# Two edits to a six-layer fp32 kernel: the variance per head in the chunk stage, and experts with W2 stationary and the gates on VectorE

**Profiler page.** The page is one execution under the profiler, slowest core; times in us unless marked ns, Lnnn a source line. Parts: engine busy times, 40 slices in busy tenths (PEclk is TensorE's granted clock), DMA queues, the critical chain, the costliest instruction groups (busy, mean ns, idle before and its releaser), DMA issues. The chain is left out here.

```text
span 1525.6 us, 30695 instructions
## 1 busy us (share of the span) xinstructions
PE 1330.3 (87%) x10890; PEld 1033.2 (68%) x10890; DVE 830.8 (54%) x2112; ACT 667.3 (44%) x1391; POOL 330.8 (22%) x334
## 2 busy tenths in 40 slices
PE   3784598588999996799999999999999987999997
PEld 3632455276999994466766676666677666899996
DVE  4636568666333335466666666666666656333333
ACT  2434243253444442255555555555555553344443
POOL 2235433032111110422222222222222202011110
PEclk9987689696999997699999999999999997999999
DMA  4000000000000000000000000000000000000001
GB/s 136 1 1 0 0 2 2 1 1 14 22 21 21 21 21 7 4 3 2 9 1 7 0 7 0 7 0 7 0 7 0 3 1 15 15 21 21 21 21 35
DMA packets 14127, 18.10 MB, mean 12 GB/s; under 512 B 2032, under 2 KB 8560, under 8 KB 13936
## 3 DMA queue, kind: packets, MB, share of 16 engines
q1 hardware_dynamic: 14064, 17.27, 3.8%
HBM read 16.22 MB, written 1.05 MB: 11 GB/s over the span
## 5 line engine op out<-in xcount | busy, mean ns | idle before, releaser
L1188 ACT ACTIVATE layer_prob<-layer_score,layer_neg_max 128x1024 f32<-128x1024 f32 (+7 forms) x256 | 189.3, 742 | 279.2 <-DVE layer_neg_max L1248 162.8
L1456 ACT ACTIVATE layer_hidden<-layer_up,layer_weights 128x512 f32<-128x512 f32 x272 | 185.6, 688 | 241.4 <-PE layer_up L1395 241.1
L1538 DVE SCALAR_TENSOR_TENSOR layer_acc<-layer_down,layer_gates,layer_acc 128x128 f32<-128x128 f32 x512 | 144.2, 344 | 257.9 <-PE layer_down L1401 257.9
L1401 PEld LDWEIGHTS layer_down<-layer_weights,layer_hidden 128*128 128x128 f32 x2176 | 266.4, 193 | 19.2 <-issue 7.5
L1401 PE MATMUL layer_down<-layer_weights,layer_hidden 128*128 128x128 f32 x2176 | 268.1, 277 | 7.1 <-DVE layer_acc L1523 6.7
L1097 PE MATMUL layer_turned<-ident,layer_prob 128*128 128x128 f32 x1152 | 177.1, 281 | 19.5 <-ACT layer_probT L1170 18.6
L1034 POOL TENSOR_TENSOR layer_by_sin<-layer_by_sin,rope 128x512 f32<-128x512 f32 x64 | 81.4, 1272 | 468.4 <-DVE layer_by_sin L1232 468.4
L1097 PEld LDWEIGHTS layer_turned<-ident,layer_prob 128*128 128x128 f32 x1152 | 125.6, 141 | 81.1 <-issue 34.1
L1165 DVE COPY layer_probT<-layer_turned 128x384 f32<-128x384 f32 (+1 forms) x192 | 93.3, 486 | 159.0 <-PE layer_turned L1097 158.0
L1115 PE MATMUL layer_out<-layer_probT,layer_v 128*64 128x128 f32 x2304 | 154.0, 278 | 12.1 <-ACT layer_probT L1170 7.8
L1078 PE MATMUL layer_score<-layer_k,layer_q 64*128 64x512 f32 (+3 forms) x768 | 162.0, 527 | 1.9 <-ACT layer_prob L1188 1.9
(11 more groups left out here) (205 smaller groups left out, 1894.5 us busy)
## 6 DMA issues: line engine op xcount, KB each, us to landing
layer_weights<-in_experts SPq DMA_DIRECT2D x34, 257.0 KB, 2.7
rope<-in_rope SPq DMA_DIRECT2D x1, 2048.0 KB, 8.2
layer_w_in<-in_attn_in SPq DMA_DIRECT2D x8, 128.0 KB, 2.0
out<-x SPq DMA_DIRECT2D x1, 1024.0 KB, 5.1
layer_w_in<-in_attn_in SPq DMA_DIRECT2D x8, 64.0 KB, 1.7
layer_w_out<-in_attn_out SPq DMA_DIRECT2D x8, 64.0 KB, 1.7
maa_w<-in_maa_w SPq DMA_DIRECT2D x1, 320.0 KB, 7.8
mix_w<-in_mix_w SPq DMA_DIRECT2D x1, 320.0 KB, 7.8
```

Source lines behind the costliest of these rows:

```text
L1188: act.activation(prob[:, n % NPROB, head, 0:P * (i + 1)], score[:, at:at + P * (i + 1)], ACT.Exp, bias=neg_max[:, n, head:head + 1], accum ...
L1401: mm = pe.matmul(down[:, k % 2, P * j:P * j + P], hidden[:, k % 2, m, P * j:P * j + P], weights[:, parity, W2 + P * m:W2 + P * m + P], sta ...
L1456: act.activation(hidden[:, k % 2, m, :], up[:, k % 2, m, :], ACT.Gelu, bias=weights[:, parity, m:m + 1]).then_inc(gelu_done, 1)
L1538: add = dve.scalar_tensor_tensor(out=acc[:, t, :], in0=down[:, k % 2, P * j:P * j + P], scalar=gates[:, bass.ds(i * 2 + (1 + c // NC), 1), t],
```

**Starting point.**

| what | before |
| --- | --- |
| median of 3 runs | 1526.69 us |
| profiled execution, its own time | 1527.39 us |
| span of its profile | 1525.6 us |
| mean granted TensorE clock | 0.933 |
| PE busy | 1330.3 us (87%) |
| DVE busy | 830.8 us (54%) |
| ACT busy | 667.3 us (44%) |
| POOL busy | 330.8 us (22%) |
| PE, products with W2 (L1401) | 268.1 us busy, both expert stages |
| PE, three products with W1 (L1393 to L1395) | 119.3 + 107.3 + 107.8 us busy |

**Computes.**

```python
yg = y.reshape(Bn * Tn, Hh, Kk)
mu = jnp.mean(yg, axis=-1, keepdims=True)
var = jnp.var(yg, axis=-1, keepdims=True)
yn = ((yg - mu) * jax.lax.rsqrt(var + eps)).reshape(Bn * Tn, Dn) * ln_w + ln_b
...
return y * g @ W_o.T
```

```python
def _expert_stack(x, W1, b1, W2, b2):
    h = jax.nn.gelu(jnp.einsum('btd,edf->ebtf', x, W1) + b1[:, None, None, :], approximate=False)
    return jnp.einsum('ebtf,efd->ebtd', h, W2) + b2[:, None, None, :]
...
weights = jax.nn.softmax(x @ gW + gb, axis=-1)
topv, topi = jax.lax.top_k(weights, TOP_K)
gated = (jax.nn.one_hot(topi, E_ROUTER, dtype=weights.dtype) * topv[..., None]).sum(axis=-2)
router_out = _expert_stack(x, rW1, rb1, rW2, rb2)
router_enc = jnp.einsum('ebtd,bte->btd', router_out, gated)
return shared_enc + router_enc + x
```

**Patch.** Chunk stage: the variance is computed once per head (16 columns for each of 4 tiles in place of 128), root and reciprocal run on 64 columns instead of 512, ScalarE widens the result to 8 channels, and TensorE turns it back; the gate reads it from PSUM. Two of the first query spreads go from GpSimd to VectorE.

Expert stages: W2 is the stationary operand and the hidden activations move, 512 tokens at a time; a unit is one half of the hidden layer for one chunk (8 units per expert). The results of all experts add up in PSUM. Hidden activations are multiplied by the gate on VectorE before the product, with the gates as rows broadcast over the partitions (they go through DRAM, one 1 MB broadcast load per routed expert). Seven of eight units are split in a high part (ScalarE) and a low part (VectorE) and take three fp32r products; the eighth takes one plain fp32 product. GpSimd now splits W1 and W2 together, 512 wide. The product with W2 follows the one with W1 by 6 units. At the end the sum is turned by TensorE.

```diff
 # chunk stage
+                    for j in range(TPC):
+                        mm = pe.matmul(moment[:, H * j:H * j + H], square[:, P * j:P * j + P], s.head_mean[:, ::K],
+                                       start=True, stop=True)
+                    mm.then_inc(var_done, 1)
...
+                    act.activation(std[:, :], moment[:, 0:TPC * H], ACT.Sqrt, bias=eps[:, :]).then_inc(std_done, 1)
+                    act.wait_ge(inverted, c + 1)
+                    act.activation(free(rstd_wide[:, :, :]).rearrange("p (h k) -> p h k", k=K),
+                                   rstd[:, :].unsqueeze(2).to_broadcast([P, TPC * H, K]), ACT.Copy).then_inc(widened, 1)
...
-                for j in pieces:
-                    dve.reciprocal(rstd[:, P * j:P * j + P], std[:, P * j:P * j + P]).then_inc(inverted, 1)
...
+                    dve.reciprocal(rstd[:, :], std[:, :]).then_inc(inverted, 1)
 # expert stage
+    GATE_LAG, HI_LAG, LO_LAG, DOWN_LAG = 1, 2, 3, 6
+    RING, WIDE = 4, 8
+    TURN_AT = 12
...
+            def next_w(e, parity):
+
+                sp.wait_ge(gelu_done, e * UNITS - UNITS)
+                sp.wait_ge(down_done, e * UNITS - UNITS)
+                sp.wait_ge(w_step, e * 2 - 2)
+                load_w(e, parity)
...
-            load(0, 0)
-            load(1, 1)
-            with sp.Fori(0, (E - 3) // 2) as i:
-                sp.wait_ge(down_done, i * 8 + 4)
-                sp.wait_ge(w_loaded[0], i * 16 + 16)
-                load(i * 2 + 2, 0)
...
+            def split(e, at, parity):
+
+                w = raw[:, parity, 2:ROW]
+                pool.wait_ge(w_loaded[parity], (e - parity) * 8 + 16)
+                if not known(e) or e >= 2:
+                    pool.wait_ge(down_done, at - UNITS)
+                pool.tensor_tensor(w_hi[:, parity, :], w, zeros[:, :], ALU.add).then_inc(w_step, 1)
+                pool.wait_ge(w_step, e * 2 + 1)
+                pool.tensor_tensor(w_lo[:, parity, :], w, w_hi[:, parity, :].bitcast(F32), ALU.subtract).then_inc(w_step, 1)
...
+            def go_up(e, at, u, parity):
+                k, cols = u // 2, slice(W1 + P * (u % 2), W1 + P * (u % 2) + P)
+                if u == 0:
+                    pe.wait_ge(w_step, e * 2 + 2)
...
+            def go_down(e, at, u, parity):
...
+                    pe.matmul(acc[:, k, :], raw[:, parity, 2 + cols.start:2 + cols.stop], h_whole[:, parity, :], start=False,
+                              stop=True, skip_group_check=True).then_inc(down_done, 1)
+                    return
+                pe.wait_ge(lo_done, e * (UNITS - 1) + (u + 1))
...
+                pe.matmul(acc[:, k, :], w_hi[:, parity, cols], h_hi[:, u, :], start=first, stop=False, skip_group_check=True)
+                pe.matmul(acc[:, k, :], w_hi[:, parity, cols], h_lo[:, u, :], start=False, stop=False, skip_group_check=True)
+                pe.matmul(acc[:, k, :], w_lo[:, parity, cols], h_hi[:, u, :], start=False, stop=(u % 2 == 1),
+                          skip_group_check=True).then_inc(down_done, 1)
...
+            def expert(e, at, parity):
+                for u in range(UNITS):
+                    if known(at) and at + u == TURN_AT:
+                        turn_gates()
+                    go_up(e, at, u, parity)
+                    if known(at) and at + u == TURN_AT + 2 * RING:
+                        add_bias()
+                    of, v = lagging(e, u, DOWN_LAG)
+                    if v is not None:
+                        go_down(of, at if u >= DOWN_LAG else at - UNITS, v, parity if u >= DOWN_LAG else 1 - parity)
...
 # VectorE, in the order of its units: gate one unit, take the low part of another, and in the first units the comparisons
+                        if at + u < 10:
+                            compare(COMPARISONS[3 * (at + u):3 * (at + u) + 3])
+                        if at + u == 10:
+                            choose()
```

More of the change, by code:

```diff
@@ L712, in _ @@
                     pool.wait_ge(rest_done, 2 * (t - 1))
[L713 to L716, removed]
+                spread_q(pool, t, BWD).then_inc(q_spread[BWD], 1)
+                if t >= BY_DVE:
+                    spread_q(pool, t, FWD).then_inc(q_spread[FWD], 1)
+                if t == 0:
+                    pool.memset(eps[:, :], EPS).then_inc(zeroed, 1)
+                    pool.memset(v_per_head[:, :, :], 0.0).then_inc(zeroed, 1)
+                    pool.wait_ge(zeroed, 2)
                 if t >= 2:
@@ L1301, in expert_ffn_phase @@
     S = E - R
-    W1, W2 = 2, 2 + F
+    W1, W2 = 0, F
     ROW = 2 + 2 * F
+    UNITS = 2 * NC
+    GATE_LAG, HI_LAG, LO_LAG, DOWN_LAG = 1, 2, 3, 6
+    RING, WIDE = 4, 8
+    TURN_AT = 12
+    WHOLE = UNITS - 1
+    UNROLLED = 3
+    COMPARISONS = [(e, later) for e in range(R) for later in (False, True) if (e < R - 1 if later else e > 0)]
+    PAIRS = (E - UNROLLED - 2) // 2
     with ExitStack() as ctx:
@@ new lines, in expert_ffn_phase, with known, all_experts @@
+        gated_done, whole_done = sem("gated_done"), sem("whole_done")
+        ADDED = 6 + NC
+        block = ctx.enter_context(nc.Block())
+        logits = up[:, RING - 1, 0:NT * R].rearrange("p (t e) -> p t e", e=R)
+        ALL = E * UNITS
+        def known(number):
+            return isinstance(number, int)
+        def all_experts(eng, expert):
+            for e in range(UNROLLED):
+                expert(e, e * UNITS, e % 2)
+            with eng.Fori(0, PAIRS) as i:
+                expert(i * 2 + UNROLLED, i * (2 * UNITS) + UNROLLED * UNITS, 1)
+                expert(i * 2 + (UNROLLED + 1), i * (2 * UNITS) + (UNROLLED + 1) * UNITS, 0)
+            for e in (E - 2, E - 1):
+                expert(e, e * UNITS, e % 2)
@@ L1337, in _, with shared, wait_gated, lagging @@
+        def shared(e):
+            return known(e) and e < S
+        def wait_gated(eng, e, at, u):
+            if shared(e):
+                eng.wait_ge(gelu_done, at + (u + 1))
+            else:
+                eng.wait_ge(gated_done, at + (u + 1 - S * UNITS))
+        def lagging(e, u, lag):
+            if u >= lag:
+                return e, u - lag
+            return (e - 1, u - lag + UNITS) if not known(e) or e > 0 else (None, None)
         @block.sync
         def _(sp):
-            def load(e, parity):
-                sp.dma_start(weights[:, parity, :], d["experts"][bass.ds(e, 1), :, :].rearrange("a p w -> p (a w)"))\
+            def load_w(e, parity):
+                sp.dma_start(raw[:, parity, :], d["experts"][bass.ds(e, 1), :, :].rearrange("a p w -> p (a w)"))\
@@ new lines, in _ @@
+            load_w(0, 0)
+            load_w(1, 1)
+            next_w(2, 0)
+            sp.wait_ge(turned_copied, NC)
+            sp.dma_start(gate_rows, gatesT[0:E, :]).then_inc(g_loaded[0], 16)
+            sp.wait_ge(g_loaded[0], 16)
+            load_g(2, 0)
+            load_g(3, 1)
+            next_w(3, 1)
+            with sp.Fori(0, PAIRS) as i:
+                for step in range(2):
+                    next_w(i * 2 + (4 + step), step)
+                    next_g(i * 2 + (4 + step), step)
@@ L1356, in _ @@
+            next_w(E - 1, 0)
+            next_g(E - 1, 0)
         @block.gpsimd
         def _(pool):
[L1358 to L1363, removed]
             pool.memset(zeros[:, :], 0.0).then_inc(zeroed, 1)
@@ L1366, in _ @@
             pool.wait_ge(zeroed, 1)
-            pool.wait_ge(w_loaded[0], 16)
-            split(0, 0)
             pool.memset(gates[:, 0:S, :], 1.0).then_inc(zeroed, 1)
+            pool.memset(beats[:, :, :, :], 0.0).then_inc(zeroed, 1)
             pool.memset(gatesT[:, :], 0.0).then_inc(zeroed, 1)
[L1371 to L1378, removed]
@@ L1383, in _ @@
+            all_experts(pool, split)
         @block.tensor
@@ L1387, in _ @@
             mm.then_inc(logits_done, 1)
[L1389 to L1396, removed]
@@ L1398, in down_chunk @@
-            def down_chunk(k, parity):
-                for j in range(TPC):
[L1400 to L1422, removed]
-                    turn = pe.transpose(side[0:E, g % 2, P * j:P * j + P], gates[:, :, TPC * g + j], s.ident[:, :])
-                turn.then_inc(turned_done, 1)
-            for g in range(NC):
-                if g < 2:
-                    pe.wait_ge(turned_copied, NC - 1 + g)
-                else:
-                    pe.wait_ge(bias_added, g - 1)
-                for j in range(TPC):
-                    at = 512 * g + P * j
-                    mm = pe.matmul(side[:, g % 2, P * j:P * j + P], gatesT[:, at:at + P], s.expert_b2[:, :],
-                                   start=True, stop=True)
-                mm.then_inc(bias_done, 1)
@@ new lines, in turn_gates, with add_bias @@
+            def turn_gates():
+                pe.wait_ge(gate_step, ADDED + 2)
+                pe.wait_ge(zeroed, 4)
+                for g in range(NC):
+                    pe.wait_ge(gelu_done, TURN_AT - RING + g + 1)
+                    for j in range(TPC):
```

(124 more changed lines are left out.)

214 lines of the change are left out of this document (91 added, 123 removed).

**Outcome.** New time over old: 1.0683, so slower.

| what | before | after |
| --- | --- | --- |
| median of 4 runs each | 1525.04 us | 1629.41 us |
| ratio, 95% interval | | 1.0683 (1.0634 to 1.0732) |
| span of the profile | 1525.6 us | 1625.1 us |
| PE busy | 1330.3 us | 1328.8 us |
| stage by stage, us: start and first FFN | 64.8 | 65.2 |

The stages are cut where VectorE starts the statistics of the next layernorm. The chunk stage gave 13.5 us, each expert stage lost 55.5 and 57.4 us, and the stages without an edit stayed. TensorE is as busy as before (1330.3 and 1328.8 us) in a span 99.5 us longer.

What follows compares the result with a forecast made beforehand. The prediction took TensorE to bound the expert stages, with weights now coming late. It summed 1526.7 + 42 (expert waits less saved work) + 6 (start and end) - 11 (chunk stage), about 1563, and predicted 1560 us, range 1535 to 1582.

Steps and rivals of the forecast that it cites:

- weights that come late: Expert stages: an expert's load waits for the last W2 product of the expert two before; load, passes and handovers some 5.6 us.
- Six products with W1 at 0.23 us, and the same pace for the new ones; an expert is 11.3 us of TensorE work: Expert stages: 45 fp32r products, 10.4 us, and one plain fp32 product, 0.9 us, make 11.3 us, 1.4 us less per expert.
- ScalarE and VectorE keep up: Expert stages: ScalarE's Gelus and roundings take 9.7 us per expert, so it keeps up with TensorE, VectorE about as well.
- TensorE waits about 2.8 us per expert: Expert stages: twelve products, 2.8 us, stand against some 5.6 us of load, GpSimd passes and handovers, leaving a 2.8 us wait.
- so an expert takes 14.1 us instead of 12.7: Expert stages: 11.3 us of work plus the 2.8 us wait; for 15 experts in two stages +42 us.
- Start and end add some 3 us net per stage: Expert stages: comparisons, ranking pass and splits at the start and the turned sum at the end add +6 us in all.
- The chunk stage gives 11 us: Chunk stage: the reciprocals, 14.0 us of VectorE, nearly go, but the chain gets two more links: -11 us.
- The other side: Expert stages: loads and splits hide behind TensorE's work, all gains stay, near 1475 us; chance of faster 0.12.

**Why the prediction was right about the direction and wrong about the size.**

The forecast was slower, 1560 us (1535 to 1582); measured were 1629.4 us. The cause that was named, weights that come late, is the right one; but the forecast loss was 36 us and the measured one 104, and the largest part that was missed is the clock behind each wait.

**The main cause: the weights of an expert come too late, and TensorE stands still and then runs at half clock.** In the change the load of an expert waits for the last W2 product of the expert two before; that product now trails the one with W1 by six of an expert's eight units (a unit is one half of the hidden layer for 512 tokens), so only 12 products are left to cover the load and GpSimd's two passes that split the weights. In the trace of the changed kernel this shows in both expert stages as 15 waits of 3.5 us in the mean (52.6 and 52.3 us), each ended by GpSimd's second pass, and as 103 and 116 products that lie 0.43 us apart instead of 0.23 us behind them: 149 us in all. Shown by undoing it: with a third weight buffer and the same arithmetic in the same order on TensorE the waits are gone, and of the slow products only those at the start of the stages are left (12 and 15); an expert took 11.1 us instead of 16.4 and the two expert stages together 465.7 us instead of 620.5. That kernel took 1501.2 us instead of 1629.4, and 1481.3 us once TensorE's code was moved so that the softmax stage was as before.

Point by point:

- "Six products with W1 at 0.23 us, and the same pace for the new ones; an expert is 11.3 us of TensorE work": right. Without waits an expert takes 11.1 us, and before it was 12.7. The edit's gain is real, and larger than forecast: 17 experts at 1.6 us in two stages, 54 us, where the forecast took 15 at 1.4.
- "ScalarE and VectorE keep up": right in the result, and tighter than said for VectorE. Without the waits it was busy 19.70 of 20 us while TensorE was busy all 20.
- "TensorE waits about 2.8 us per expert": mis-sized. The mean wait is 3.5 us, 21 us more over 30 experts. The load took the forecast 2.7 us from issue to landing; at one boundary of the second stage (1424 to 1432 us) the passes took 1.36 and 1.42 us, not 1.27, the load was issued 0.3 us after the product that frees the buffer had ended, and the twelve products covered 2.6 us, not 2.8. With the handovers the path took 6.2 us where 5.6 had been forecast. The 1.27 us were read from GpSimd's work in the softmax stage, another stage.
- **The step that failed: "so an expert takes 14.1 us instead of 12.7".** It added the wait to the work and left the pace of the work as it was. Behind a standstill of this length TensorE's granted clock went to 0.50 (1432.7 to 1435.7 us, the 1.2 GHz level), and eight or so products of the next units came 0.43 us apart instead of 0.23: 44 us in the two stages that no term of the sum held. The expert timed around this wait took 16.4 us: 11.1 of work, 3.4 of wait, and 1.9 that is mostly this clock. With 14 spare products to keep TensorE busy through the wait, the weights as late as ever, the kernel took 1583.8 us instead of 1629.4, and no fp32r product was slow behind a filled wait. The Trainium skill, page "TensorE: Matmul & The Clock Gate", Part 1, says that the throttled state is the default and that activity releases it, and in its section on oscillation that a wait in a loop can be paid again in every round; this trace agrees, with slow products behind 12 and 13 of the 15 waits of the two stages, and none behind a wait that is filled.
- "Start and end add some 3 us net per stage": too little. With 52.3 us of waits and 23.2 us of slow products lost, and 27.2 us of work gained, 48.3 us of the second stage's 57.4 are told; about 9 us are left for the start (splits behind the memsets, comparisons on VectorE among the first units, TensorE idle for 5.0 us until the gates are chosen) and the turned sum at the end. How these 9 us divide was not tried; where the third buffer takes the waits away, the stages less 17 experts are still 7 and 5 us longer than before, so a few of the 9 us went with the waits.
- "The chunk stage gives 11 us": right. The stage with the edit took 261.8 us instead of 275.3, and the reciprocals fell from 14.0 to 2.2 us. As a kernel of its own the edit took 1536.3 us, 8 us more than before, because it moves TensorE's later code, which cost 20 us in the softmax stage; moving the code again took those 20 us back. That in the full change the code lies well, and the gain stood, is luck: the forecast did not ask where the code would lie.
- The other side, "the loads hide after all, near 1475 us": it did not happen in the change, but its price was close: with the third buffer that hides them, and the code moved, it is 1481.3 us, of which 11.4 us are waits that the experiment itself added at the start.

The sum, forecast against measured: waits 84 and 105 us; clock 0 and 44; work -42 and -54; start and end 6 and 19 (not measured by itself, but what is left of the two stages); chunk stage -11 and -13.5. Together 37 and about 100 us; the two profiles' spans differ by 99.5 us.

**What to carry to other kernels.**

When a product is made to trail the work that feeds it, look at what its completion frees: by the timeline a longer lag leaves less time to refill the buffer (other lags were not run), and one more buffer (here some 16 KB per partition by the shapes of its tiles) took 155 us off the two expert stages. Price a wait of TensorE with the slow matmuls behind it and not only with its length; spare matmuls that keep it busy get that part back even where the wait itself has to stay. And before a small difference is laid to an edit, compare the stages that it does not touch: a stage with unchanged code was 18 us longer here with nothing but wait instructions added ahead of it.

**What was not expected of the hardware.**

**The place of a loop in the instruction stream.** The softmax stage, whose code no edit touches, took 676 to 678 us in five kernels and 696 to 702 us in three, with 39 to 41 and 84 to 86 blocks of 16 KB on the instruction queue over the whole kernel. Adding only wait instructions at the start of the kernel before turned 39 blocks into 84 and 677.8 us into 696.0; the same means turned the two others back. In the slow kernels TensorE stands still at every jump back of the stage's loop, five times for 2.3 to 4.1 us, and the granted clock can fall behind it (0.50 from 841 to 845 us with the third buffer). The line of the kernel before with waits added, from TensorE's timeline: the first product of the loop's third pass, with no engine to wait for:

```profile
877.83 1.99 PE L1080 MATMUL layer_score<-layer_k,layer_q 64*128 64x512 f32 x8 [2.37 <-issue]
```

The Trainium skill, page "Runtime: NRT & Kernel Launch", section "Instruction fetch mechanics", gives TensorE room for 2048 instructions, filled in blocks of 256. That is eight blocks, and the trace agrees in so far as a loop that had brought in eight blocks by the end of its first pass was not fetched again, while the slow one brought in nine in each of its middle passes. Room alone does not explain it: a pass is 1603 instructions in the program as built and touches seven blocks, or eight where it starts late in a block, and either would fit. Two things are open. Up to two blocks more arrive than a pass touches, so fetching may run ahead of the loop's end and push its start out; this is argued, not tested. And by the bare count the loop starts 26 to 66 instructions into a block in four of the fast kernels, 195 in the one with the spare products, and 163 to 175 in the three slow ones. This parts fast from slow only if some 61 to 80 instructions lie ahead of the program, which no run shows. That the place of the code decides is shown; where the limit lies is not.

**GpSimd and VectorE stretch beside each other.** In the kernel after, VectorE's subtraction at 1428.93 us took 1.58 us beside GpSimd's pass over the weights, against 0.68 us elsewhere. With the third buffer, where VectorE hardly pauses, GpSimd's first pass over the weights took 3450 ns in the mean against 1425 ns. The mean hides two kinds: 18 of the 34 took 4.6 to 6.3 us and the others 1.1 to 1.7, while the second pass never took over 1.7 us:

```profile
L1455 POOL TENSOR_TENSOR layer_w_hi<-layer_raw,layer_zeros 128x512 fp32r<-128x512 f32 x34 | 117.3, 3450 | 212.1 <-DMA layer_raw<-in_experts 197.6
```

The Trainium skill, page "SBUF — State Buffer", section "SBUF: two separate sides", says that a VectorE instruction with two inputs in SBUF and a GpSimd one take the shared ports in turn, each for its whole length; instructions stretched by one turn (1.58 us) agree with it. A pass of 4.6 us or more is longer than one turn would make it, and why only the first pass stretches so far stays open: no run here took the two apart.
